# A decoder layer on one core: stacks built SBUF to SBUF, chains on a step table, and the attention's output turned on TensorE

## The edit

**Stacks without DRAM.** q and k are split in two parts of type fp32r, high (ScalarE's copy from PSUM) and low (one VectorE subtraction from PSUM, `low_part`). Three products are stacked in three slots of 32 rows: high, high, low for q; high, low, high for k. `stack_q` moves a query piece with three DMAs of 256 KB from SBUF to SBUF. A row holds one channel of a tile of 4 heads (first attention) or 2 heads (second), 8 tiles per unit. The keys come three times from PE in the first attention (item "k1": the same product written to three groups of 32 output rows) and by three DMAs in the second (`stack_k`). GpSimd then makes one copy per head with the other heads' rows set to zero (`pad`, a tensor_scalar with a 0/1 column, 8 of 256 elements per partition for a unit of the first attention, 4 of 1024 for one of the second, on 104 or 100 partitions). Nothing is cleared beforehand.

**Scores.** The contraction is over 96 rows in pass 1 and 104 or 100 in pass 2, in fp32r. In the first attention each block of 128 queries by 128 keys by 4 heads is one matmul of 512 columns, three blocks per pass. In the second attention pass 1 has two of 256 and two of 512 columns, pass 2 four of 256 and four of 128. The mask is now added after the scores. VectorE's maxima come out negated. They are split in two parts, turned by one transposition and sent by one DMA.

**Output.** Two steps after its pass 2, each group's raw output is transposed on PE (item "flip", two of 128 columns, into the unused half of bank 6, with its own pair of semaphores) and copied by ScalarE to `flat`, tokens on the partitions. VectorE divides by the sums ("scale"), PE turns the unit back (item "back", four transpositions), and "out" follows. There is no put, no fetch and no DRAM scratch.

**Chains on a table.** Every chain item has an absolute step (`CHAIN`, `READY`, `Q1_AT` and so on). With them the step table has 40 steps with both passes, 8 with pass 1 alone, 8 with pass 2 alone and 4 with neither ahead of the experts, which begin at step 60. Of the chains only that of (1,3), and the gates of batches 1 and 2, lie behind it. Newton steps run on VectorE with three instructions instead of four each; the normalisation of rows moves from VectorE to GpSimd. Weights are issued on ScalarE's queue. The gates take 3 instructions instead of 5 to spread the two chosen weights. Forty transpositions of the identity stand at the start of PE's queue.

```diff
-Q_PART = (0, 1, 2, 0, 1, 0)
-K_PART = (0, 0, 0, 1, 1, 2)
-STACK = len(Q_PART)
-
-ROWS = P - PARTS
+SLOT = 32
+SLOTS = 3
+SUMS = SLOTS * SLOT
+
+TILES = 8
+
...
+RUN = 4
-AFTER_PLACE = 4
-WEIGHTS_FROM, WEIGHTS_EVERY = 16, 2
-K2_AT = (5, 13, 24, 33)
-NEG_AT, PASS2_AT = 2, 4
-PASS2_FIRST_AT = 6
+HPT = (4, 2)
+WEIGHTS_AT = (5, 13, 12, 16, 17, 21)
+TURN_AT = ((0, 0), (0, 0), (1, 1))
+Q1_AT = (2, 9, 18)
+K1_AT = (5, 10, 17)
+V1_AT = (7, 14, 25)
+K2_AT = (19, 29, 34, 42)
+V2_AT = (23, 31, 37, 43)
+PAD_AT = {
+    (0, 1): (3, 7),
+    (0, 2): (13, 15),
+    (0, 3): (17, 18),
+    (1, 0): (24, 24),
+    (1, 1): (31, 31),
+    (1, 2): (38, 39),
+    (1, 3): (43, 43),
+}
+PASS2_AT = 3
+READY = (0, 5, 14, 15, 29, 38, 40, 39)
+FLIP_AT = 2
-    (0, 0): (False, 0, 3, 10, 5, 7, 18, 20, 3),
-    (0, 1): (False, 0, 3, 11, 5, 7, 18, 21, 3),
-    (0, 2): (False, 1, 3, 9, 4, 7, 19, 21, 3),
-    (0, 3): (True, 1, 3, 10, 5, 6, 12, 13, 3),
-    (1, 0): (False, 0, 1, 8, 4, 6, 16, 18, 3),
-    (1, 1): (False, 1, 3, 10, 5, 8, 19, 21, 3),
-    (1, 2): (False, 4, 5, 12, 7, 9, 20, 21, 2),
-    (1, 3): (False, 3, 4, 13, 6, 8, 18, 21, 2),
+    (0, 0): (19, 43, 45, 22, (23, 23), 23, 50, 53),
+    (0, 1): (24, 52, 55, 28, (29, 30), 30, 64, 67),
+    (0, 2): (31, 68, 71, 35, (35, 36), 36, 76, 77),
+    (0, 3): (38, 80, 81, 41, (41, 42), 42, 87, 87),
+    (1, 0): (42, 89, 91, 45, (46, 47), 47, 99, 100, 50, 53),
+    (1, 1): (49, 102, 103, 52, (54, 54), 54, 112, 112, 59, 60),
+    (1, 2): (51, 109, 111, 55, (55, 57), 55, 116, 119, 60, 62),
+    (1, 3): (59, 121, 122, 63, (65, 65), 66, 137, 139, 70, 71),
+INIT_AT = (1, 0, 2)
...
+            scale, back, out, spread, newton, norm, turn, project, *gates = CHAIN[a, b]
+            self.late(scale, "scale", a, b)
+            self.add(back // 2, back % 2, ("back", a, b))
+            self.add(out // 2, out % 2, ("out", a, b))
+            self.between.setdefault(out // 2, []).append(("added", a + 1, b))
+            self.late(spread, "spread", a + 1, b)
+            for i, at in enumerate(newton):
+                self.late(at, "newton", a + 1, b, i)
+            self.hook(norm, "norm", a + 1, b)
+            self.add(turn // 2, turn % 2, ("turn", a + 1, b))
+            self.add(project // 2, project % 2, ("q2" if a == 0 else "router", b))
...
+            def stack_q(a, b):
+                piece = ("q1", "q2")[a], b
+                buf = dense_of[piece] % NPB
+                sp.wait_ge(s_high, split_of[piece] + 1)
+                place_free(a, b)
+                for i, part in enumerate((high, high, low)):
+                    if i == 2:
+                        sp.wait_ge(*copied(*piece))
+                    sp.dma_start(q_stack[SLOT * i:SLOT * i + SLOT, place_of(a, b), :, :]
+                                 .rearrange("p t s -> p (t s)").bitcast(F32),
+                                 part[:, buf, :, :].rearrange("p c s -> p (c s)").bitcast(F32))\
                       .then_inc(s_qst[a][b], 16)
...
+            def pad(a, b, half):
+                unit = B * a + b
+                if half == 0:
+                    if unit >= NPLACE:
+                        pool.wait_ge(s_p2, 2 * last_group[(unit - NPLACE) // B, (unit - NPLACE) % B] + 2)
+                    if a == 0:
+                        pool.wait_ge(*copied("k1", b))
+                    else:
+                        pool.wait_ge(s_kst[b], 16 * SLOTS)
+                rows = slice(0, SUMS + 2 * HPT[a])
+                heads = k_heads[rows, place_of(a, b), :, :]
+                for j in range(HPT[a]):
+                    if a == 0:
+                        dst, src = heads[:, HG * half + j, :], k_rep[rows, half, :]
+                    else:
+                        dst = heads[:, G1 * half + j:G1 * half + G1:2, :]
+                        src = k_rep[rows, 4 * half:4 * half + 4, :]
+                    pool.tensor_scalar(dst, src.bitcast(F32), head_mask[a][rows, j:j + 1], 1.0, ALU.mult, ALU.mult)\
+                        .then_inc(s_pad, 1)
...
+                elif kind == "flip":
+                    n = it[1]
+                    a, b, g = GROUPS[n]
+                    d, unit = DH[a] + 1, B * a + b
+                    if unit >= 2:
+
+                        act.wait_ge(s_norm, unit - 1)
+                    heads = slice(2 * (g % RUN) + g // RUN, H1, G1) if a == 0 else slice(HG * g, HG * g + HG)
+                    last = copy(flat_of(a, b)[:, :, heads, :],
+                                src.rearrange("p (q j r) -> p q j r", q=2, j=HG)[:, :, :, 0:d])
...
+                        link(dve.reciprocal(o_rec[:, :, 0:h], view[:, :, :, d]))
+                        if unit >= 1:
+                            dve.wait_ge(*in_psum("back", (unit - 1) // B, (unit - 1) % B))
+                        dve.tensor_tensor(o_norm[:, :, :].rearrange("p q (d h) -> p q h d", h=h), view[:, :, :, 0:d],
+                                          o_rec[:, :, 0:h, None].to_broadcast([P, 2, h, d]), ALU.mult)\
+                           .then_inc(s_norm, 1)
...
+            def low_part(piece):
+                kind, b = piece
+                src = area(piece)
+                dve.wait_ge(s_high, split_of[piece] + 1)
+                if kind == "k1":
+                    rows = k_rep[SLOT:2 * SLOT, 0:2, :]
+                    dve.tensor_tensor(rows, src[SLOT:2 * SLOT, :].rearrange("p (c t) -> p c t", c=2),
+                                      rows.bitcast(F32), ALU.subtract).then_inc(s_item[0], 1)
+                    return
+                buf = dense_of[piece] % NPB
+                src = src.rearrange("p (c t) -> p c t", c=KC)
+                scale = {"q1": D1 ** -0.5, "q2": D2 ** -0.5, "k2": 1.0}[kind]
+                dve.scalar_tensor_tensor(low[:, buf, :, :], src, scale, high[:, buf, :, :].bitcast(F32),
+                                         ALU.mult, ALU.subtract).then_inc(s_item[0], 1)
...
+            for _ in range(WARM):
+                pe.transpose(ps[:, VBANK, 0:P], ident[:, :], ident[:, :])
...
+            def hide(bank, width, cols):
+                blk = ps[:, bank, :].rearrange("p (h k) -> p h k", k=width)[:, :, cols]
+                return mm(blk, identb[:, :], mask[:, None, :].to_broadcast([P, 512 // width, P]), False, True)
...
+                q = q_stack[0:SUMS, place, :, :]
+                k = k_heads[0:SUMS, place, :, :]
+                if a == 0:
+                    t = g // RUN
+                    for bank, qb, kb in ([(0, 0, 0)], [(1, 1, 0), (2, 1, 1)])[part]:
+                        last = mm(ps[:, bank, :], q[:, g, P * qb:P * qb + P],
+                                  k[:, HG * t:HG * t + HG, P * kb:P * kb + P], True, qb != kb)
+                    last = hide(2 * part, P, slice(0, P))
+                elif part == 0:
+                    for x in range(2):
+                        last = mm(ps[:, 0, S * x:S * x + S], q[:, g + 4 * x, 0:P],
+                                  k[:, 2 * g + G1 * x:2 * g + G1 * x + 2, 0:P], x == 0, False)
+                    last = hide(0, P, slice(0, P))
+                else:
+                    for x in range(2):
+                        mm(ps[:, 1 + x, :], q[:, g + 4 * x, P:S], k[:, 2 * g + G1 * x:2 * g + G1 * x + 2, :], True, False)
+                        last = hide(1 + x, S, slice(P, S))
                 last.then_inc(s_p1, 1)
...
+                rows = slice(0, SUMS + 2 * HPT[a])
+                q = q_stack[rows, place, :, :]
+                k = k_heads[rows, place, :, :]
+                if a == 0:
+                    t = g // RUN
+                    for bank, qb, kb in ([(3, 0, 0)], [(4, 1, 0), (5, 1, 1)])[part]:
+                        last = mm(ps[:, bank, :], k[:, g, P * kb:P * kb + P], q[:, RUN * t:RUN * t + RUN, P * qb:P * qb + P])
+                else:
+                    for x in range(part, part + 1):
+                        for j in range(2):
+                            last = mm(ps[:, 3 + x, S * j:S * j + S], k[:, 2 * g + G1 * x + j, 0:P],
+                                      q[:, g + 4 * x, :])
+                    for u in range(HG if part == 1 else 0):
+                        last = mm(ps[:, 5, P * u:P * u + P], k[:, 2 * g + G1 * (u // 2) + u % 2, P:S],
+                                  q[:, g + 4 * (u // 2), P:S])
                 last.then_inc(s_p2, 1)
...
```

823 lines of the change are left out of this document (385 added, 438 removed).

## What the kernel has to compute

```python
x = x + attn(layernorm(x))      # 32 heads of 8 channels, 8 key/value groups, causal softmax, @ Wo
x = x + xattn(layernorm(x))     # 16 heads of 16 channels, keys/values from a 64-channel latent, causal
x = x + ffn(layernorm(x))       # 8 experts of 176 channels, the best two per token, and a shared one
```

```python
scores = einsum('bagst,...', q, k) / sqrt(D);  probs = softmax(where(causal, scores, -inf))
out = probs @ v, heads side by side, @ Wo
routed = sum over the two chosen experts of gate * (silu(x @ w_gate) * (x @ w_up)) @ w_down
```

## Where the time went without the edit

| | |
|---|---|
| runs | 490.05, 485.36, 489.76 us; median 489.76 |
| profiled execution: its span | 486.7 us |
| TensorE busy, mean granted clock | 356.6 us (73%), 0.876 |
| VectorE, ScalarE, GpSimd busy | 277.0, 190.6, 171.0 us |
| DMA moved | 32.18 MB in 44042 packets |
| HBM read, written | 20.87 MB, 10.42 MB |

### One profiled run, no edit

One profiled execution on the slowest core, in us unless ns is written; L12 is line 12 of the kernel. 1 busy time (PEld: TensorE's weight loads), 2 busy tenths in 40 slices (PEclk: granted clock), 3 DMA queues, 4 the chain that ended last, 5 costly groups with the idle time before them and its releaser, 6 DMA issues.

```text
span 486.7 us, 7429 instructions
## 1 busy us (share of the span) xinstructions
PE 356.6 (73%) x2742; PEld 247.3 (51%) x2742; DVE 277.0 (57%) x523; ACT 190.6 (39%) x339; POOL 171.0 (35%) x274
## 2 busy tenths in 40 slices
PE   0070868959968988749773657858969797899996
PEld 0050645525534554435542435536657585677785
DVE  6980684843973686636563755643855646453442
ACT  1020223555634745625732111772324254444442
POOL 9900111442541524515421201641531532343441
PEclk9995897988996998978988775887978798999999
DMA  7018092194595780570681501001100000010001
GB/s 219 0 42 90 27 115 60 49 102 131 156 113 189 167 184 11 126 161 1 145 140 46 100 23 36 3 24 52 37 0 2 0 1 0 1 44 1 1 2 43
DMA packets 44042, 32.18 MB, mean 66 GB/s; under 512 B 2662, under 2 KB 42342, under 8 KB 44006
## 3 DMA queue, kind: packets, MB, share of 16 engines
q1 hardware_dynamic: 44006, 31.71, 30.8%
HBM read 20.87 MB, written 10.42 MB: 64 GB/s over the span
## 4 chain that ended last, share of the span: by engine, by line
PE 29%; DMA 28%; issue 14%; DVE 9%; POOL 8%; SPq 8%; ACT 4%; DVEq 0%; POOLq 0%; ACTq 0%
PE ps L1028 15%; PE ps L1034 13%; DMA o_raw<-o_raw 9%; DMA q_stack<-q_parts 7%; DMA k_stack<-k_parts 4%; DMA q_parts<-parts 4%; SPq L533 2%; DVE newton L215 2%; SPq L513 2%; ACT probs L786 2%; POOL up_half L693 2%; POOL probs L684 2%; DMA q_stack<-neg_T 2%; DMA r_T<-o_raw 1%; POOL down_half L699 1%
## 5 line engine op out<-in xcount | busy, mean ns | idle before, releaser
L684 POOL TENSOR_SCALAR_AFFINE_SELECT probs<-probs 128x512 f32<-128x512 f32 x96 | 61.9, 649 | 157.1 <-ACT probs L781 94.1
L1034 PE MATMUL ps<-x_half,up_half 128*128 128x512 f32 (+1 forms) x312 | 84.9, 425 | 4.1 <-POOL up_half L693 4.1
L1028 PE MATMUL ps<-mask,identb 128*128 128x512 bf16 x96 | 40.9, 426 | 54.5 <-DMA q_stack<-q_parts 26.6
L959 DVE TENSOR_REDUCE rowmax<-ps 128x4 f32<-128x1024 f32 x48 | 58.6, 1221 | 31.3 <-PE ps L1028 31.2
L1034 PEld LDWEIGHTS ps<-x_half,up_half 128*128 128x128 f32 (+1 forms) x312 | 61.2, 202 | 20.1 <-issue 4.1
L693 POOL TENSOR_TENSOR up_half<-up_s,up_half 128x512 fp32r<-128x512 f32 (+1 forms) x26 | 33.5, 1288 | 95.0 <-ACT up_half L720 95.0
L1028 PE MATMUL ps<-k_stack,q_stack 125*128 125x128 bf16 x576 | 61.5, 236 | 2.7 <-DVE rowmax L959 2.7
L956 DVE TENSOR_REDUCE rowmax<-ps 128x4 f32<-128x512 f32 x48 | 32.9, 686 | 50.3 <-PE ps L1028 50.0
L1028 PEld LDWEIGHTS ps<-k_stack,q_stack 125*128 125x128 bf16 x576 | 47.2, 106 | 26.3 <-issue 7.7
L1028 PE MATMUL ps<-q_stack,k_stack 128*128 128x128 bf16 (+1 forms) x288 | 52.7, 302 | 10.1 <-DMA q_stack<-neg_T 8.6
L786 ACT ACTIVATE probs<-ps 128x1024 f32<-128x1024 f32 x48 | 49.3, 1027 | 25.9 <-PE ps L1028 25.5
(11 more groups left out here) (111 smaller groups left out, 484.7 us busy)
## 6 DMA issues: line engine op xcount, KB each, us to landing
up_s<-in_w_up SPq DMA_DIRECT2D x4, 792.0 KB, 6.9
q_parts<-parts SPq DMA_DIRECT2D x16, 192.0 KB, 2.3
q_stack<-q_parts SPq DMA_DIRECT2D x8, 384.0 KB, 5.5
k_stack<-k_parts SPq DMA_DIRECT2D x4, 768.0 KB, 7.0
q_stack<-q_parts SPq DMA_DIRECT2D x8, 256.0 KB, 6.1
o_T<-o_raw SPq DMA_DIRECT2D x8, 256.0 KB, 4.1
k_parts<-parts SPq DMA_DIRECT2D x8, 192.0 KB, 2.7
down<-in_w_down SPq DMA_DIRECT2D x2, 768.0 KB, 7.2
```

What stands on the lines that cost most here:

```text
L684: pool.affine_select(out=blk, in_=blk, compare_op=ALU.is_ge, fill=0.0, base=0, pattern=[[0, HG], [1, P]], channel_multiplier=-1).then_inc( ...
L959: dve.tensor_reduce(m[:, NH[a]:2 * NH[a]][:, hs], ps[:, 1:3, :].rearrange("p u (h k) -> p h u k", h=HG), AX.XY, ALU.max).then_inc(s_max, 1)
L1028: return pe.matmul(dst, lhsT, rhs, start=start, stop=stop)
L1034: last = pe.matmul(dst, a, b, start=start and k == 0, stop=stop and k == len(todo) - 1, **more)
```

## On the chip

New time over old: 0.8268, so faster.

The kernel after takes 402.77 us (median of four runs, 400.92 to 403.59), the one before 488.19 (four runs beside it). The ratio is 0.8268, with a 95% interval of 0.8214 to 0.8322. The forecast was 414 with a range of 390 to 446. The profiled execution has a span of 399.2 us.

The account below looks back on a forecast made before the run. About 175 us of the chain were held to be transfers and their issue. Start 21, attention work 223, holes 24 and experts 143 sum to 411, plus 3.1 gives 414 us; range 390 to 446.

Parts of the forecast that it names:

- Start, 21: Time to the first scores: 49.4 us becomes 21, bounds 18 and 25, without stack clearing and DRAM trips.
- Attention, PE's work, 223: PE's busy time in attention: 163 us of steps, a clean one 3.05, plus 60 of items; 206.4 before.
- Attention, holes, 24: PE's idle time in attention: 24 us instead of 72, bounds 5 and 50, as the DRAM trips vanish.
- The rows of maxima 6: Attention: the one transfer of each row of maxima lands late, 0.5 us for each of 12, bounds 0 and 16.
- The paddings 7: Second attention: GpSimd's head paddings delay the masks by 2.5 us per unit, 7 in all, bounds 0 and 21.
- Bank 7, 5: Attention: items sharing bank 7 wait for the previous item's copy, some ten double steps at 0.5 us, 5 in all.
- the second rival: GpSimd becomes late: paddings at 2.7 us each cost 21 instead of 7, norms 4 more; 438 us, chance 0.10.
- Experts, 143: Expert stretch: 158.8 us becomes 143, from 61 for 13 chunks, 14 between them and an unchanged second half of 67.6.
- the 14 for what stands between the chunks: First expert half: remaining chain items, gates, table loads, a half-clock chunk and the norm add 14 us, bounds 8 and 25.
- The first, holes that stay: Attention's 72 us of holes belong to the order of work, not to DRAM, and stay; 469 us, chance 0.11.
- The third: Attention's fp32r scores run at the fp32 price, 0.98 us per 512 columns against 0.243; 626 us, chance 0.03.
- The fourth: Start gains less: warming transposes or POOL hold the first norm, only the 12.4 us trip goes; 430 us, chance 0.05.

Follow-up runs that it names:

- the two tables: Norm-on-VectorE kernel (391.96 us) with batch 3's second keys, values and paddings earlier: 403.55 us; or with the chain from (0,3)'s output to its query piece earlier: 394.72 us.
- the moved chain: Kernel with divided values sent through DRAM (437.64 us), with the steps behind that trip moved later in the table for some units: 436.94 us.

## Review

### Why the prediction was right, and where it missed

**What bounds before, and the three stretches.** Right. DMA left the chain and all three stretches gained.

**Start, 21.** 18.35. The norm ended at 8.0 as worked out (8.1), and the forty transpositions at 8.0, not 9.5. The transfers and the first four paddings (eight took 4.45 us from 15.8 on) ended while PE was at its turns, which ran until 18.3, so that no wait stood ahead of the scores.

**Attention, PE's work, 223.** 225.3. The clean step of 3.05 was 3.08; fp32r scores cost what they cost in the experts, strided heads and 96 rows or not, and the 128-column ones 0.145. The three column groups of k1 did overlap: q1 and k1 together took 3.86 us.

**Attention, holes, 24.** 22, but the terms were not those of the sum:
- Stacks 0: shown by the run with their trips put back (403.08).
- The rows of maxima 6: nothing. No PE wait names their transfer; a step with a "neg" takes 3.19 against 3.09.
- The paddings 7: 0.3 us in the masks. I took 1.5 us each and 3.5 of slack; they took 1.21 and the slack was 5. (Four units at 2.5 would have been 10, not 7.) By the Trainium skill's GPSIMD Engine Reference, section 4.1, one-input work runs roughly at line rate there, which I had estimated at 0.9; the measured 1.21 lies between that and the 1.5 of the sum, and with a slack of 5 the term is gone by either. For the norm, also of one input, the trace does not agree: 1220 ns for 256 columns against 577 on VectorE.
- Bank 7, 5, and the last four steps, 6: about right. PE's waits for ScalarE's copies and VectorE's low parts add up to 8.5 us, 4.3 of them in the last four steps, where PE has 6.7 us of holes (250.87 to 265.70).
- In the sum at nothing: the norm on GpSimd, 7.6 us of waits (1.2 are left with it back on VectorE), and VectorE's maxima and their negation (neg_row, neg_pair), 3.9.

**The step that failed** is the norm's move. I wrote "The norm moves to GpSimd's queue ahead of up_half, 1", for the experts alone, and gave attention nothing; only the second rival had it, at 4. An instruction moved off an engine with slack onto a slower one costs the difference wherever PE waits for it. That 24 met 22 was luck in part: the rows and the paddings, 13 us in the sum, were nothing, and the norm and the maxima, 11.5 us, stood in their place. Steps 42 and 43 together are 8.6 us longer than their prices: 2.5 of them a wait for xn, 1.8 PE's own work at the lower clock.

**Experts, 143.** 133.5, the main miss of 9.5 us, 8.1 of it in the first 13 chunks. I had the cadence of 4.69 carried over as if nothing touched it; the diff changed one operand of one matmul there, and it became 4.41. But that is not what made the first half short, for with 24 rows it is as short. What was mis-sized is the 14 for what stands between the chunks: 67.3 less 61 is 6.3. Which of its terms was too large was not tried. In the second half the cadence gives 2.9 us from silu to silu, of which 1.4 are seen in the stretch (67.6 to 66.2).

**The rivals.** The first, holes that stay: no, although the two tables and the moved chain show that the table is what holds now. The second, GpSimd late: the price of 2.7 us per padding did not come; with the paddings doubled, 2.4 us, its mechanism did, and cost 16 us. The third: the type was at its own price. The fourth: the start did shorten, by 31 us. Of these a run shows 3.1 (the Newton steps); the rest, the clears and the first stack's trip, is read from the timelines and was not put back.

### What to carry over

A wait that names a load may belong to the chain behind it: putting the one transfer back by itself shows what it was worth in the new step table (0.3 us for all stacks but the first, 35 for the output). Before small work moves to another engine, look for who waits for it, and on which engine its neighbours share access with it. An operand that is short of 128 rows can cost more than the same padded with zeros (0.28 us for the gates' matmul), and the time follows only where PE itself sets the pace.

### What the hardware showed that I had not expected

**VectorE beside GpSimd.** An fp32 tensor_scalar on VectorE waited until GpSimd's memset ended (4.04 and 5.82 us instead of 0.17 for two elements, 8.16 instead of 0.74 for the norm), while tensor_tensor and scalar_tensor_tensor ran at 0.16 under the same memsets. The memset whose end at 15.45 let the second one go (9.65 to 15.47) in the kernel before, and the one over the norm in the run with three Newton instructions:

```profile
12.79 2.66 POOL L668 MEMSET k_stack<- 128x3072 uint32 x1
```

```profile
15.40 3.65 POOL L674 MEMSET q_stack<- 128x4096 uint32 x1
```

Under GpSimd's paddings, which read SBUF, tensor_tensor is held too (1.04 against 0.16), while reductions from PSUM kept their 0.69 and 1.23. The Trainium skill's page SBUF — State Buffer, section "SBUF: two separate sides", describes an exclusive lock that the two share, taken by VectorE in a two-port mode, or with two SBUF inputs against a GpSimd operation that reads SBUF; the rows agree with it, if the held fp32 tensor_scalar ran in such a mode, which no row says.

**A matmul of 24 rows among those of 128** costs 0.28 us more in each chunk than the same with 128 rows, in both kernels. The groups of its weight loads, of the kernel after and of the same with 24 rows (busy, mean ns | idle before):

```profile
L1042 PEld LDWEIGHTS ps<-gates_T,select 128*128 128x128 bf16 x22 | 2.2, 98 | 6.0 <-issue 6.0
```

```profile
L1042 PEld LDWEIGHTS ps<-gates_T,select 24*128 24x128 bf16 x22 | 2.0, 90 | 8.1 <-issue 8.1
```

The idle time ahead of the load is 8.1 / 22 = 0.37 us with 24 rows and 6.0 / 22 = 0.27 with 128. That 0.1 is a third of the 0.28; where the rest lies, and why, was not tested.

**A load from SBUF was not faster than one from DRAM.** The DMA issues of the run with the stacks through DRAM, and of the kernel after (count, KB, median us to landing):

```profile
q_stack<-st SPq DMA_DIRECT2D x21, 256.0 KB, 3.3
```

```profile
q_stack<-high SPq DMA_DIRECT2D x14, 256.0 KB, 4.9
```

The same 256 KB land in 3.3 us from DRAM and in 4.9 from SBUF (the latter the high parts alone; the low parts took 6.0). The store ahead of a load from DRAM, 2.0 to 4.1 us, comes on top. And a store beside three such transfers took 6.54 us instead of 2.1.

**The granted clock** differed between executions with the same program up to there: from 28 to 36 us it was 0.58 in that of the kernel after and 1.00 in that with the norm on VectorE, worth 2.9 us. Nothing in the programs tells them apart, and why was not found. In the kernel after it is at its lowest in the slices from 200 and from 260 us on (0.5 each), behind the waits of step 43 and in the transposes and routers at the end of attention.
